# Window attention as a loop of its own, and diagonal squares beside the product features

## What was changed

The class held two copies of several methods, and in Python the later one counts. The diff deletes the later copies of `prelude`, `superchunk` and `chunk_attn` (426 lines), and ends the first `chunk_attn` with the two lines that hand the chunk on. So the first copies take effect. `prelude` and `superchunk` are the same in both; `chunk_attn` is not. What differs between the version that counted before and the one that counts after:

```diff
-        _, dk = build_phi(self.kphi, self.kf_tm, self.kf_h, self.prev_kd)
-        t_phiv, dq = build_phi(self.qphi, self.qf_tm, self.qf_h, self.prev_kd)
-        for (dst, fh) in dk + dq:
-            OP("gpsimd", "tensor_tensor", dst, fh, fh, ALU.mult, after=[t_phiv])
-        t_phi = OP("gpsimd", "engine_nop", after=[t_phiv])
+        off = 17
+        t_phiv = None
+        for i in range(FEAT):
+            n = FEAT - i
+            if n > 1:
+                OP("vector", "tensor_tensor", k3d[:, :, off + 1:off + n],
+                   khh3[:, :, i:i + 1].broadcast_to([128, NH, n - 1]),
+                   ktm3[:, :, i + 1:FEAT], ALU.mult)
+                t_phiv = OP("vector", "tensor_tensor", q3d[:, :, off + 1:off + n],
...
+            off += n
+        off = 17
+        for i in range(FEAT):
+            n = FEAT - i
+            OP("gpsimd", "tensor_tensor", k3d[:, :, off:off + 1],
+               khh3[:, :, i:i + 1], khh3[:, :, i:i + 1], ALU.mult,
+               after=[t_sc, self.prev_kd])
+            OP("gpsimd", "tensor_tensor", q3d[:, :, off:off + 1],
+               qhh3[:, :, i:i + 1], qhh3[:, :, i:i + 1], ALU.mult)
+            off += n
+        t_phig = OP("gpsimd", "engine_nop")
+        self.prev_phig = t_phig
+        t_phi = t_phiv
...
+        for hg in range(4):
+            tsC = None
+            for j, h in enumerate(hs4):
+                tsC = OP("tensor", "matmul", self.pb3[:, 128 * j:128 * (j + 1)],
...
+            self.prev_yw = tyw
...
+            win_toks.append(tnw)
...
         for hg in range(4):
...
-                             after=[t_phi, self.lr["pT"], self.prev_yl])
+                             after=[t_phi, t_phig, self.lr["pT"], self.prev_yl])
...
-            tsC = None
-            for j, h in enumerate(hs4):
-                tsC = OP("tensor", "matmul", self.pb3[:, 128 * j:128 * (j + 1)],
...
-            self.prev_yw = tyw
...
-            OP("vector", "reciprocal", self.smal[:, 12:16], self.smal[:, 8:12])
+            rc = OP("vector", "reciprocal", self.smal[:, 12:16], self.smal[:, 8:12],
+                    inc="v")
```

More of the change, by code:

```diff
@@ L754, in chunk_attn @@
             self.lr["pb3"] = tkva
[L755 to L758, removed]
+        if self.castage < 10:
+            return
+        self.prev_kd = t_kd2
+        self.pending_tail = (C, concat_last, self.prev_yl)
     def OP(self, *a, **k):
@@ L797, in load_x @@
             after=[self.xfree[C % 2]] + list(after_extra), inc=("dx", 16))
[L799 to L913, removed]
-            self.prev_tts = tts
-            t_ev = OP("vector", "tensor_copy", hT3[:, :, 128 * c:128 * (c + 1)],
-                      self.pT.rearrange("p (s w) -> p s w", s=8),
-                      after=[tts, self.sup_done], inc="v")
-            self.lr["pT"] = t_ev
-            h_toks.append(t_ev)
-        h_all = h_toks[-1]
-        if self.stage < 2:
-            return
-        pp = [self.lr["pb01"], self.lr["pb01"]]
-        wq3 = self.wq_s.rearrange("p (s w) -> p s w", s=8)
-        wk3 = self.wk_s.rearrange("p (s w) -> p s w", s=8)
-        wv3 = self.wv_s.rearrange("p (s w) -> p s w", s=8)
-        k3 = self.k_sup.rearrange("p (s w) -> p s w", s=8)
-        for mj in range(8):
-            hf = mj % 2
-            tk = None
-            for kk in range(8):
-                tk = OP("tensor", "matmul", self.pb01[:, 512 * hf:512 * (hf + 1)],
-                        wq3[:, kk, 128 * mj:128 * (mj + 1)], hT3[:, kk, :],
-                        start=(kk == 0), stop=(kk == 7),
-                        after=[self.tk_wq, h_all, pp[hf]],
-                        inc=("t" if kk == 7 else None))
-            pp[hf] = OP("vector", "tensor_copy", self.q_dm[:, 512 * mj:512 * (mj + 1)],
-                        self.pb01[:, 512 * hf:512 * (hf + 1)],
-                        after=[tk, self.sup_done], inc="v")
-        tk_q = (pp[0], pp[1])
-        for mj in range(8):
-            hf = mj % 2
-            tk = None
-            for kk in range(8):
-                tk = OP("tensor", "matmul", self.pb01[:, 512 * hf:512 * (hf + 1)],
-                        wk3[:, kk, 128 * mj:128 * (mj + 1)], hT3[:, kk, :],
-                        start=(kk == 0), stop=(kk == 7),
-                        after=[self.tk_wk, pp[hf]],
-                        inc=("t" if kk == 7 else None))
-            pp[hf] = OP("vector", "tensor_copy", self.k_sup[:, 512 * mj:512 * (mj + 1)],
-                        self.pb01[:, 512 * hf:512 * (hf + 1)],
-                        after=[tk, self.sup_done], inc="v")
-        tk_k = (pp[0], pp[1])
-        v65 = self.v_sup.rearrange("p (c h e) -> p c h e", c=4, e=65)
-        for c in range(4):
-            for nh in range(2):
-                hf = nh
-                tk = None
-                for kk in range(8):
-                    tk = OP("tensor", "matmul", self.pb01[:, 512 * hf:512 * (hf + 1)],
-                            hT3[:, kk, 128 * c:128 * (c + 1)],
-                            wv3[:, kk, 512 * nh:512 * (nh + 1)],
-                            start=(kk == 0), stop=(kk == 7),
-                            after=[self.tk_wv, pp[hf]],
-                            inc=("t" if kk == 7 else None))
-                pp[hf] = OP("vector", "tensor_copy",
-                            v65[:, c, 8 * nh:8 * (nh + 1), 0:64],
-                            self.pb01[:, 512 * hf:512 * (hf + 1)]
-                                .rearrange("p (h e) -> p h e", e=64),
-                            after=[tk, self.sup_done], inc="v")
-        tk_v = (pp[0], pp[1])
-        self.lr["pb01"] = pp[1]
-        if self.stage < 3:
-            return
-        for c in range(min(4, self.natt)):
-            self.chunk_attn(S, c, 4 * S + c, tk_q, tk_k, tk_v)
-        kt = OP("vector", "tensor_copy",
-                self.ktail.rearrange("p (s w) -> p s w", s=8),
-                k3[:, :, 384:512], inc="v")
-        vt = OP("vector", "tensor_copy", self.vtail[:, :],
-                self.v_sup[:, 3 * NH * 65:4 * NH * 65], inc="v")
-        self.ktail_tok = kt
-        self.vtail_tok = vt
-        self.sup_done = self.prev_kd
@@ L986, in chunk_attn @@
-    def chunk_attn(self, S, c, C, tk_q, tk_k, tk_v):
-        OP, tsc = self.OP, self.tsc
-        vr = self.v_sup[:, c * NH * 65:(c + 1) * NH * 65]
-        first_c = (c == 0)
-        vprev = self.vtail if first_c else \
-            self.v_sup[:, (c - 1) * NH * 65:c * NH * 65]
-        def kslice(h_or_sl, width=128, prev=False, whole_slice=True, off=0):
-            sl = h_or_sl
-            if prev and first_c:
-                return self.ktail[:, 128 * sl + off:128 * sl + off + width]
-            base = 512 * sl + 128 * (c - 1 if prev else c)
-            return self.k_sup[:, base + off:base + off + width]
-        qp3 = self.q_pad.rearrange("p (s two w) -> p s two w", s=8, two=2)
-        qd3 = self.q_dm.rearrange("p (s w) -> p s w", s=8)
-        OP("vector", "tensor_copy", qp3[0:64, :, 0, :],
-           qd3[0:64, :, 128 * c:128 * (c + 1)],
-           after=[tk_q[0], tk_q[1], self.prev_qpad_read])
-        tqp = OP("vector", "tensor_copy", qp3[64:128, :, 1, :],
-                 qd3[64:128, :, 128 * c:128 * (c + 1)], inc="v")
-        tk1 = None
-        for sl in range(8):
-            tk1 = OP("tensor", "matmul", self.pb2[:, 32 * sl:32 * (sl + 1)],
-                     self.q_dm[:, 512 * sl + 128 * c:512 * sl + 128 * (c + 1)],
-                     self.wqf_s[:, :], start=True, stop=True,
-                     after=[tk_q[0], tk_q[1], self.tk_wqf, self.lr["pb2"]],
-                     inc=("t" if sl == 7 else None))
-        t_qftm = OP("vector", "tensor_copy", self.qf_tm[:, :], self.pb2[:, 0:256],
-                    after=[tk1], inc="v")
-        tk2 = None
-        for sl in range(8):
-            tk2 = OP("tensor", "matmul", self.pb2[:, 256 + 32 * sl:256 + 32 * (sl + 1)],
-                     kslice(sl), self.wkf_s[:, :], start=True, stop=True,
-                     after=[tk_k[0], tk_k[1], self.tk_wkf, t_qftm],
-                     inc=("t" if sl == 7 else None))
-        t_kftm = OP("vector", "tensor_copy", self.kf_tm[:, :], self.pb2[:, 256:512],
-                    after=[tk2], inc="v")
-        self.lr["pb2"] = t_kftm
-        self.emit_tail()
-        if self.castage < 1:
-            return
-        tsc("vector", self.qf_h[:, :], self.qf_tm[:, :], INV_SQRT2, None, ALU.mult)
-        tsc("vector", self.kf_h[:, :], self.kf_tm[:, :], INV_SQRT2, None, ALU.mult)
-        def build_phi(dst, f_tm, f_h, war):
-            d3 = dst.rearrange("p (h w) -> p h w", h=NH)
-            f3 = f_tm.rearrange("p (h w) -> p h w", h=NH)
-            fh3 = f_h.rearrange("p (h w) -> p h w", h=NH)
-            OP("vector", "memset", d3[:, :, 0:1], 1.0, after=[war])
-            OP("vector", "tensor_copy", d3[:, :, 1:17], f3[:, :, :])
-            off = 17
-            tk = None
-            diag = []
-            for i in range(FEAT):
-                n = FEAT - i
-                if n > 1:
```

(174 more changed lines are left out.)

## The computation

```python
h = rmsnorm(x, norm_w)
q, k, v = h @ Wq, h @ Wk, h @ Wv                 # 16 heads of 64
q_phi = taylor_feature_map(q @ Wqf)              # 1 + 16 + 136 = 153 features
k_phi = taylor_feature_map(k @ Wkf)
lin = linear_attention_causal(q_phi, k_phi, v)   # chunks of 128, running kv sum
win = sliding_window_attention(q, k, v)          # window 64, softmax
x + concatenate([lin, win], -1) @ Wout
```

## Where the time went without the edit

| | before |
|---|---|
| runs | 11,373.66 and 11,570.95 us, median 11,472.31 |
| profiled execution, its own time | 11,403.26 us |
| its span on core 0, the slowest | 11,401.7 us |
| spans of the other cores | 11,252.9 to 11,349.9 us |
| mean granted clock of TensorE, core 0 | 0.773 |
| busy over the span | PE 62%, weight load 30%, DVE 18%, ACT 23%, POOL 3% |
| the same from 0 to 1150 us (first attention stage) | PE 406.2 us, DVE 344.3, ACT 189.4, POOL 79.9; clock 0.62 |

### Its profile

One profiled execution on the slowest core, in us unless ns is written; L12 is line 12 of the kernel. 1 busy time (PEld: TensorE's weight loads), 2 busy tenths in 40 slices (PEclk: granted clock), 3 DMA queues, 4 the chain that ended last, 5 costly groups with the idle time before them and its releaser, 6 DMA issues.

```text
span 11401.7 us, 105300 instructions; the slowest of 8 cores (11252.9 to 11401.7 us)
## 1 busy us (share of the span) xinstructions
PE 7083.2 (62%) x37091; PEld 3438.1 (30%) x37091; DVE 2086.6 (18%) x5005; ACT 2610.3 (23%) x3813; POOL 389.1 (3%) x1150
## 2 busy tenths in 40 slices
PE   2342887788334378868833437887883342887886
PEld 1221333333122133333312223333331221333332
DVE  2232111011233211101123321110112232111111
ACT  1211222222221122222221112222222211222223
POOL 0000000000000000000000000000000000000000
PEclk7565898899556589989965658998995565998998
DMA  2002224322200222342220022233222002224222
GB/s 48 8 1 46 46 46 70 66 46 46 59 1 8 42 49 46 60 76 46 46 59 1 8 42 49 46 66 70 46 46 59 4 1 46 46 46 91 46 56 50
DMA packets 177366, 493.84 MB, mean 43 GB/s; under 512 B 13008, under 2 KB 13008, under 8 KB 176848
## 3 DMA queue, kind: packets, MB, share of 16 engines
q0 software_dynamic: 158864, 453.02, 22.8%
q1 hardware_dynamic: 17984, 34.09, 1.0%
HBM read 923.32 MB, written 16.78 MB: 82 GB/s over the span
## 4 chain that ended last, share of the span: by engine, by line
PE 61%; DMA 11%; DVE 8%; ACT 7%; issue 6%; another core or an unknown queue 3%; POOL 3%; DVEq 1%; ACTq 0%; POOLq 0%; SPq 0%
PE pb L90 34%; PE pbA L90 14%; DMA arena<-w2t 10%; PE pbB L90 10%; ACT arena L90 6%; DVE arena L90 6%; PE pT L90 3%; POOL arena L90 3%; DMA arena<-x 1%; ACT t L90 1%; DVEq L89 1%; DVE smal L90 0%; DVE kvb L90 0%; DMA out<-t 0%
## 5 line engine op out<-in xcount | busy, mean ns | idle before, releaser
L90 PE MATMUL pb<-arena 128*128 128x512 bf16 (+3 forms) x19328 | 3968.4, 369 | 1466.9 <-DMA arena<-w2t 1222.9
L90 PEld LDWEIGHTS pb<-arena 128*128 128x128 bf16 (+1 forms) x19328 | 1876.7, 104 | 3510.0 <-issue 1624.8
L90 ACT ACTIVATE arena<-pb,arena 128x512 bf16<-128x512 f32 x2048 | 1407.4, 687 | 3442.0 <-PE pb L90 3345.7
L90 PE MATMUL pbA<-arena 128*128 128x512 bf16 x6656 | 1541.4, 393 | 100.7 <-DMA arena<-wout 63.3
L90 PE MATMUL pT<-idbf,arena 128*128 128x128 bf16 (+1 forms) x3072 | 417.0, 304 | 1876.1 <-POOLq L90 1031.4
L90 DVE TENSOR_TENSOR arena<-arena 128x512 bf16<-128x512 bf16 (+16 forms) x2016 | 731.5, 363 | 4473.2 <-ACT arena L90 2974.5
L90 PE MATMUL pbB<-arena 128*128 128x512 bf16 (+1 forms) x5504 | 1088.7, 343 | 315.5 <-DVE arena L90 315.5
L90 PEld LDWEIGHTS pbA<-arena 128*128 128x128 bf16 x6656 | 667.0, 101 | 945.2 <-issue 213.8
L90 PEld LDWEIGHTS pT<-idbf,arena 128*128 128x128 bf16 (+1 forms) x3072 | 272.2, 130 | 2004.2 <-issue 1994.9
L90 PEld LDWEIGHTS pbB<-arena 128*128 128x128 bf16 x5504 | 527.6, 104 | 869.9 <-issue 386.7
L90 ACT ACTIVATE arena<-pT 128x512 bf16<-128x512 bf16 (+1 forms) x512 | 303.1, 592 | 1624.0 <-PE pT L90 1599.3
(11 more groups left out here) (84 smaller groups left out, 1778.8 us busy)
## 6 DMA issues: line engine op xcount, KB each, us to landing
arena<-w2t POOLq DMA_DIRECT2D x32, 4352.0 KB, 42.9
arena<-w0t POOLq DMA_DIRECT2D x32, 4096.0 KB, 30.0
arena<-w1t POOLq DMA_DIRECT2D x32, 4096.0 KB, 49.6
arena<-x SPq DMA_DIRECT2D x32, 512.0 KB, 3.6
arena<-wout POOLq DMA_DIRECT2D x4, 4096.0 KB, 63.9
out<-t SPq DMA_DIRECT2D x4, 4096.0 KB, 14.9
arena<-wq POOLq DMA_DIRECT2D x4, 2048.0 KB, 18.7
arena<-wk POOLq DMA_DIRECT2D x4, 2048.0 KB, 31.4
```

Source lines behind the costliest of these rows:

```text
L90: r = getattr(e, meth)(*args, **kw)
```

## Forecast, written ahead of the run

The prediction took the attention chunk's chain through four engines, not TensorE, as the bound: 15.3 us x 32, about 490 us, less 150 us hold-up, net 340 us from 11,390; it gave 11,040 us, range 10,880 to 11,180.

## On the chip

The edit saved 3.6% of the run time.

The kernel after is faster. Its ratio to the kernel before is 0.964, 95% interval 0.957 to 0.971; as medians 11,313 us (12 runs) against 11,410 us (10 runs). The kernel after took 10,917, 10,975 and 11,028 us, the kernel before 11,358 to 11,420 us in six executions; the means differ by 409 us.

What follows compares the result with a forecast made beforehand.

Steps and rivals of the forecast that it cites:

- what bounded the stage: Attention stage: each chunk is a chain through four engines; transposes wait 32 us a chunk for GpSimd, last 13 the squares.
- the gain is taken once: Attention chunk: squares start beside the product features, and the window attention of all heads fills their place.
- the hold-up of VectorE and GpSimd: Squares beside product features: engines hold each other up by 8.5 - 3.8 = 4.7 us a chunk, 150 us in all.
- the window part of a group: Four head groups after the transposes: each shorter by its window part, 4 x 3.35 = 13.4 us a chunk.
- the transposes start: After the window groups (1.8 us, then three of 3.35 us): transposes start near 482.9 instead of 484.3, 1.4 us sooner.
- the half microsecond: VectorE's end of the chunk: half a microsecond comes off, counted in the 15.3 us a chunk.
- The sum: Whole chunk: 15.3 us saved, times 32 about 490 us; less 150 us hold-up, net 340 us from 11,390.
- The way to no gain: Engines exclude each other, features end 13 us later: 2 us a chunk stay, 11,320 us; chance of within 2% 0.12.

## Looking back

### Why the prediction was right, and where it was off

**The cause.** In the kernel before, GpSimd's 32 squares ran 13 us a chunk, from 471.1 to 484.0 in the chunk followed, while no other engine had work, and the transposes of all four head groups waited for them. With the squares alone started beside VectorE's products, and nothing else changed, the kernel took 10,923 and 10,939 us on another chip (the kernel before took 11,336 us there), much as with the whole change (10,917 to 11,028), and the chunk fell from 99.3 to 85.8 us. Taking this wait off the chain is the main cause of the 3.6%.

**Right: what bounded the stage.** The prediction took a chunk as one chain through four engines, with TensorE waiting 32 us a chunk, of which the last 13 were the squares. 13.2 us times 32 chunks is 420 us; the medians of cores 0 to 3 differ by 445 us.

**Right: the gain is taken once.** The prediction had the window attention fill the place of the squares and did not add the two halves. With the window attention moved and the squares left behind the last product, the kernel took 10,997 and 11,006 us, also most of the gain: either half hides the same 13 us. Together they bring little over the early squares, 85.0 against 85.8 us in the chunk followed and 82.1 against 83.3 on average.

**Mis-sized: the hold-up of VectorE and GpSimd.** The prediction took off 4.7 us a chunk, 150 us in all: GpSimd's whole busy time of 8.5 us, less the 3.8 us in which VectorE sits idle between its products. Measured: products with the squares beside them 13.5 us, with no squares at all 13.4 us. The step that failed is to take the whole busy time of a square for time in which VectorE must stand still. The two engines do hold each other up, but only for a part of a square. Single instructions of the kernel after show it (start, length):

```profile
414.52 0.41 DVE L90 TENSOR_TENSOR arena<-arena 128x240 bf16<-128x240 f32 x1
414.68 0.37 POOL L90 TENSOR_TENSOR arena<-arena 128x16 bf16<-128x16 f32 x1
...
423.53 0.26 POOL L90 TENSOR_TENSOR arena<-arena 128x16 bf16<-128x16 f32 x1
423.54 0.29 DVE L90 TENSOR_TENSOR arena<-arena 128x64 bf16<-128x64 f32 x1
```

A square took 260 to 268 ns in the kernel before, with VectorE idle. The first one here starts inside a product and takes 0.37 us: it ends 0.12 us behind the product's end. On core 0 that held for all 438 squares that started inside a product of 144 to 240 elements and would by their usual length have ended sooner: they ended 115 to 127 ns behind it, and took up to 416 ns. The second square starts 0.02 us ahead of a product, and there the product is the longer one, 291 ns where those of its size took 239 in the kernel before. So GpSimd mostly waits, on an engine with 10.4 us to spare, and VectorE seldom: over the 32 chunks its products grew by 2.7 us in all, 0.1 us a chunk. An estimate from these numbers: a square needs about the last 0.12 us of its 0.265 for itself, 32 x 0.12 = 3.8 us a chunk, and VectorE leaves 13.5 - 9.9 = 3.6 us free, about 0.1 us behind each product. The gaps hold nearly all of it.

The Trainium skill, "SBUF — State Buffer", section "Who interferes with whom", says that a VectorE instruction with two SBUF inputs contends with a GpSimd instruction that reads SBUF, and that whoever issues first keeps the other out. The products are such instructions, and the trace agrees in who waits: the square where it came second (0.37 for 0.265 us), the product where it did (291 for 239 ns). The price is read from the stretches, 0.1 us a chunk.

**Mis-sized: the window part of a group.** The prediction took 3.35 us out of each of the four groups, from the first window score to the end of the last value matmul, 13.4 us a chunk. The groups fell from 48.6 to 37.4 us, 11.2 us, 2.8 us each. The window scores had started before the modelled end of the matmuls ahead of them, and the kv matmuls before that of the last value matmul, by about 0.2 us each, so that the stretch from start to end counted both overlaps; measured from one group's first transpose to the next one's, a group went from 12.1 to 9.3 us. In return the transposes start 24.5 us behind the products' start and not 27.2, 2.7 us sooner where 1.4 were predicted: a window group takes 3.15 us and the products 0.3 us less.

**Without a row: the half microsecond.** The prediction took half a microsecond more off VectorE's end of the chunk. It came, as the k projection followed the q projection after 2.8 us instead of 3.4, but it gained nothing in the chunk followed: the output projection behind it took 9.4 us instead of 8.9, and the part up to the products stayed at 23.4 us. Why it was slower is open; over the run both kernels spread from 8.4 to 10.0 us there.

**The sum.** 15.3 us a chunk predicted without the hold-up, 14.1 measured on average. The too long window part and the smaller slips cost 1.2 us of it, about 40 us in all, and the hold-up, nearly all of which did not come, gave 150 back. So the kernel gained 445 us by the medians of cores 0 to 3, and 409 us by its slowest cores, where 340 were predicted: part of the error of 150 us was hidden by the other. (11,390 less 340 is 11,050 and not 11,040 us; this changes nothing.)

**The way to no gain** was that both engines exclude each other and the products end 13 us later. They do exclude each other for a part of each instruction, but the products ended 0.3 us sooner than before (13.4 us from the first memset against 13.7).

### What to carry to other kernels

When one engine alone works while all others wait, ask first whether its inputs were ready earlier: here they were ready 14 us before, and one changed wait was worth nearly as much as the whole rebuilt loop. When two engines may exclude each other, don't add their busy times: look in the trace for the instructions that grew, and for how long after the other's end they last. Two edits that hide the same interval are not to be added; write down what runs beside what in each, and take the interval once. Read the length of a section of a chain from one start to the same start in the next round, not from a start to a modelled end, and expect the wait that is removed to turn up in part under another name.

### What the runs showed of the hardware that was not expected

VectorE multiplies with two fp32 inputs in SBUF and GpSimd multiplies that read SBUF overlap in the trace, VectorE busy 9.9 us and GpSimd 9.1 us of 13.5, and yet they exclude each other in part. A GpSimd square of 128x16 that started inside a VectorE product and had to wait ended 115 to 127 ns behind that product's end, however long the wait (438 cases with products of 144 to 240 elements); alone it takes 265 ns. VectorE's instructions kept their length where they had started first: those of 128x240 took 408 ns before and after, those of 128x128 294 and 294 ns. Those of 128x64, half of which a square preceded by 0.02 us or so, grew from 239 to 264 ns on average.

Not every VectorE instruction does this. With the squares beside the window attention, a square lay wholly inside VectorE's scaling, which reads one operand from PSUM (`pbB`) and one from SBUF, and kept its length; four such cases took 265 to 267 ns:

```profile
176.87 0.42 DVE L90 TENSOR_TENSOR arena<-pbB,smal 128x256 bf16<-128x256 f32 x1
176.97 0.27 POOL L90 TENSOR_TENSOR arena<-arena 128x16 bf16<-128x16 f32 x1
```

Inside the masks, which have both operands in SBUF, squares took up to 549 ns and ended 120 to 126 ns behind the mask. So a square averaged 265 ns alone, 284 to 297 ns beside the products and 301 ns beside the window attention; the 32 of the chunk followed took 12.9, 13.5 to 14.0 and 13.8 us.
